# Local attention: the reciprocal lengths of q and k by ScalarE's square root and VectorE's reciprocal in place of GpSimd's power

## The edit

The sum of squares goes to a buffer `ss` of its own. ScalarE takes its square root into `root`, one step behind the projection (`lengths(i - 1)` after P of step i, the last one after T of step 6). VectorE clamps the root at 1e-12 and takes the reciprocal, in two linked instructions, ahead of its last multiplication. GpSimd's clamp and power of this stage are gone; its power in `ln_rstd` stays.

```diff
--- before.py
+++ after.py
@@ -1270,6 +1270,8 @@
         raw = s.sb("raw", [P, 3, HD])
         sq = s.sb("sq", [P, 3, HD])
         turned = s.sb("turned", [P, 3, HD])
+        ss = s.sb("ss", [P, 3, H])
+        root = s.sb("root", [P, 3, H])
         rn = s.sb("rn", [P, 3, H])
         gs = s.sb("gs", [P, FHC, QT])
         h2 = s.sb("h2", [P, FHC, QT])
@@ -1277,7 +1279,7 @@
         mv = s.sb("mv", [P, QB, 2])
         rstd = s.sb("rstd", [P, QB])
         names = ATT_SEMS + ("loaded init dve_step pool_step mv_ready rstd_ready xq_ready hs_ready a_done a_used d_done d_used "
-                            "raw_ready ss_ready rn_ready turned_ready qk_ready ").split()
+                            "raw_ready ss_ready root_ready turned_ready qk_ready ").split()
         q = {n: s.sem(n) for n in names}
         ps = s.banks()
         wqkv = W[:, F_QKV:F_QKV + 3 * HD].rearrange("p (w n) -> p w n", w=3)
@@ -1411,6 +1413,13 @@
                 @block.scalar
                 def _(act):
                     ar = a_ring()
+
+                    def lengths(i):
+                        act.wait_ge(q["ss_ready"], i + 1)
+                        if i >= 3:
+                            act.wait_ge(q["qk_ready"], i - 2)
+                        act.activation(root[:, i % 3, :], ss[:, i % 3, :], ACT.Sqrt).then_inc(q["root_ready"], 1)
+
                     for w, i in steps:
                         if w not in ("O", "X", "P", "T", "H", "G"):
                             continue
@@ -1437,6 +1446,10 @@
                         elif w == "G":
                             ins = act.activation(gs[:, i, :], bank, ACT.Gelu, bias=b1(1, i))
                         ins.then_inc(q["a_used"], 1)
+                        if w == "P" and i >= 1:
+                            lengths(i - 1)
+                        elif w == "T" and i == NI - 2:
+                            lengths(NI - 1)
                     if now:
                         att_scalar(act, q, ps, a, H, 1.0, T)
 
@@ -1457,11 +1470,6 @@
                             pool.wait_ge(q["qk_ready"], i - 2)
                         pool.tensor_tensor(t[:, :, 0:half], r[:, :, half:dh], bc(sn[:, 0:half].unsqueeze(1), [P, H, half]), ALU.mult)
                         pool.tensor_tensor(t[:, :, half:dh], r[:, :, 0:half], bc(sn[:, half:dh].unsqueeze(1), [P, H, half]), ALU.mult).then_inc(q["turned_ready"], 1)
-                        pool.wait_ge(q["ss_ready"], i + 1)
-                        step += 1
-                        pool.tensor_scalar(rn[:, i % 3, :], rn[:, i % 3, :], 1e-24, None, ALU.max).then_inc(q["pool_step"], 1)
-                        pool.wait_ge(q["pool_step"], step)
-                        pool.tensor_tensor(rn[:, i % 3, :], rn[:, i % 3, :], neghalf[:, 0:H], ALU.pow).then_inc(q["rn_ready"], 1)
 
                 @block.vector
                 def _(dve):
@@ -1479,7 +1487,7 @@
                         dve.wait_ge(q["a_used"], a_at[("P", i)])
                         if i >= 3:
                             dve.wait_ge(q["qk_ready"], i - 2)
-                        dve.tensor_reduce(rn[:, i % 3, :], sq[:, i % 3, :].rearrange("p (h d) -> p h d", h=H), AX.X, ALU.add).then_inc(q["ss_ready"], 1)
+                        dve.tensor_reduce(ss[:, i % 3, :], sq[:, i % 3, :].rearrange("p (h d) -> p h d", h=H), AX.X, ALU.add).then_inc(q["ss_ready"], 1)
 
                     tiles = [hn[:, b, :] for b in range(QB)]
                     wide = lambda t: t.rearrange("p (b c) -> p b c", b=QB)
@@ -1498,7 +1506,9 @@
                             ch.link(dve.tensor_tensor(raw[:, sl, :], raw[:, sl, :], turned[:, sl, :], ALU.add))
                             if i + 1 < NI:
                                 square_sum(i + 1)
-                            dve.wait_ge(q["rn_ready"], i + 1)
+                            dve.wait_ge(q["root_ready"], i + 1)
+                            ch.link(dve.tensor_scalar(rn[:, sl, :], root[:, sl, :], 1e-12, None, ALU.max))
+                            ch.link(dve.reciprocal(rn[:, sl, :], rn[:, sl, :]))
                             dve.tensor_tensor(r3, r3, bc(rn[:, sl, :].unsqueeze(2), [P, H, dh]), ALU.mult).then_inc(q["qk_ready"], 1)
                         elif w == "W":
                             dve.tensor_tensor(x1[:, :, :], R[:, bass.ds(last, QB), :], wide(dr.take(dve)), ALU.add).then_inc(q["d_used"], 1)
```

## What the kernel has to compute

```python
def l2norm(t):
    return t / jnp.clip(jnp.linalg.norm(t, axis=-1, keepdims=True), 1e-12)

def _layer(x, wqkv, qs, ksc, wo, lg, lb, w1, b1, w2, b2):
    h = shift_token(x)
    q, k, v = jnp.split(h @ wqkv, 3, axis=-1)
    q, k, v = (to_heads(q), to_heads(k), to_heads(v))
    q = l2norm(q) * qs
    k = l2norm(k) * ksc
    q, k = rotary_xpos(q, k)
    o = local_attention(q, k, v)          # softmax over the window
    x = x + o @ wo
    h = layernorm(shift_token(x)) * lg + lb
    a, g = jnp.split(h @ w1 + b1, 2, axis=-1)
    x = x + (a * jax.nn.gelu(g, approximate=False)) @ w2 + b2
    return x

for l in range(2):
    x = _layer(x, ...)
```

## Baseline

| | us |
|---|---|
| time, median of 3 runs | 3234.16 (3232.98 to 3236.32) |
| the profiled execution, its own time | 3235.31 |
| its span in the profile | 3233.5 |
| PE busy | 2285.8 (71%) |
| DVE (VectorE) busy | 2282.5 (71%) |
| ACT (ScalarE) busy | 1481.5 (46%) |
| POOL (GpSimd) busy | 1199.7 (37%) |
| the 64 sums of squares of this stage start at | 1588.8 to 2186.3 |

### Its profile

The page is one execution under the profiler, slowest core; times in us unless marked ns, Lnnn a source line. Parts: engine busy times, 40 slices in busy tenths (PEclk is TensorE's granted clock), DMA queues, the critical chain, the costliest instruction groups (busy, mean ns, idle before and its releaser), DMA issues. The chain is left out here.

```text
span 3233.5 us, 32810 instructions
## 1 busy us (share of the span) xinstructions
PE 2285.8 (71%) x10225; PEld 1431.9 (44%) x10238; DVE 2282.5 (71%) x3876; ACT 1481.5 (46%) x2328; POOL 1199.7 (37%) x1059
## 2 busy tenths in 40 slices
PE   3777677777777777648577767775987999955452
PEld 1333223232333233247355545554886766643342
DVE  3999899988999899866566646665655554454567
ACT  3555555556555555312234423442443444323563
POOL 2666566655666566620344314441000111110001
PEclk8878888887888788978788877888888999975796
DMA  1000000000000000010000000000100000000000
GB/s 51 1 1 14 3 0 0 13 0 3 0 13 0 9 1 0 0 33 20 24 1 1 0 22 0 0 0 0 42 1 7 7 7 0 7 1 0 1 1 13
DMA packets 8177, 24.06 MB, mean 7 GB/s; under 512 B 1168, under 2 KB 2960, under 8 KB 7440
## 3 DMA queue, kind: packets, MB, share of 16 engines
q1 hardware_dynamic: 8048, 22.63, 2.2%
HBM read 21.58 MB, written 1.05 MB: 7 GB/s over the span
## 5 line engine op out<-in xcount | busy, mean ns | idle before, releaser
L458 POOL TENSOR_TENSOR m_hc<-m_h,m_Cs 128x512 f32<-128x512 f32 x512 | 691.7, 1352 | 476.7 <-DVE m_h L421 458.0
L531 PE MATMUL m_ps<-m_hc,ident 128*128 128x512 f32 x1024 | 637.6, 712 | 15.6 <-DVE m_y L427 13.2
L421 DVE TENSOR_TENSOR_SCAN m_h<-m_dA,m_ps 128x512 f32<-128x512 f32 x512 | 618.0, 1208 | 1.1 <-ACT m_dA L479 1.0
L509 PE MATMUL m_ps<-m_S,sel 96*128 96x512 bf16 x512 | 231.3, 455 | 296.2 <-DVE m_h L421 175.5
L414 DVE TENSOR_TENSOR m_ps<-m_ps,m_dtu 128x512 f32<-128x512 f32 x512 | 356.2, 696 | 89.9 <-PE m_ps L509 48.4
L479 ACT ACTIVATE m_dA<-m_dt,m_A 128x508 f32<-128x508 f32 x512 | 356.2, 717 | 123.8 <-DVE m_h L421 67.8
L531 PEld LDWEIGHTS m_ps<-m_hc,ident 128*128 128x128 f32 x1024 | 232.4, 230 | 182.4 <-issue 111.7
L509 PEld LDWEIGHTS m_ps<-m_S,sel 96*128 96x128 bf16 x512 | 54.7, 108 | 569.4 <-DVE m_h L421 276.5
L471 ACT COPY m_Cs<-m_ps 128x512 f32<-128x512 f32 x256 | 148.1, 579 | 302.2 <-PE m_ps L509 301.7
L1596 PE MATMUL q_ps<-q_junk,q_bits 128*128 128x256 bf16 x800 | 120.1, 310 | 119.1 <-DVE q_junk L1631 119.1
L732 DVE TENSOR_REDUCE cross_mx<-cross_ps 128x4 f32<-128x512 f32 x96 | 65.8, 686 | 127.2 <-PE cross_ps L652 127.2
(11 more groups left out here) (347 smaller groups left out, 5056.3 us busy)
## 6 DMA issues: line engine op xcount, KB each, us to landing
cross_ctq<-in_ctx SPq DMA_DIRECT2D x8, 512.0 KB, 4.1
f_W<-in_f_w SPq DMA_DIRECT2D x2, 1604.0 KB, 6.2
w_W<-in_c_w SPq DMA_DIRECT2D x1, 3072.0 KB, 9.7
m_taps<-in_mamba_taps SPq DMA_DIRECT2D x4, 512.0 KB, 4.3
m_Wp<-in_mamba_w SPq DMA_DIRECT2D x4, 507.0 KB, 3.6
c_selst<-in_sel SPq DMA_DIRECT2D x1, 1536.0 KB, 11.4
X<-in_x SPq DMA_DIRECT2D x1, 1024.0 KB, 4.8
cross_mrow<-in_mask_r SPq DMA_DIRECT2D x4, 256.0 KB, 4.4
```

Source lines behind the costliest of these rows:

```text
L421: dve.tensor_tensor_scan(h[:, g % 3, :], dA[:, g % 6, :], term(g), 0.0, ALU.mult, ALU.add).then_inc(q["scan_done"], 1)
L458: pool.tensor_tensor(hc[:, g % 6, :], h[:, g % 3, :], Cs[:, g // MC % 3, :], ALU.mult).then_inc(q["hc_done"], 1)
L509: return pe.matmul(ps[:, bank, :], k["sel"][:, r * P:(r + 1) * P], S[:, f % 2, :], start=True, stop=True)
L531: pe.matmul(ps[:, g % MC, :], ident[:, :], hc[:, g % 6, :], start=(i < MC), stop=(i >= NK - MC)).then_inc(q["acc_done"], 1)
```

## Timing with the edit

Run time went up by 1.1%.

The changed kernel takes 3271.13 us (median of 6 runs, 3258.10 to 3277.76) against 3233.38 us for the kernel before (6 runs): a ratio of 1.011, 95% interval 1.0088 to 1.0132. It is slower by 37.8 us. The forecast was 3253 us, between 3238 and 3274: the right direction, with about half of the size.

What follows compares the result with a forecast made beforehand. No engine was taken as full: eight steps per quad pass in order through ScalarE, GpSimd, VectorE and TensorE. 3234 us plus 27 for table loads minus 8 for shorter waits gave 3253 us, between 3238 and 3274.

Steps and rivals of the forecast that it cites:

- Table loads: ScalarE, quads with feed-forward: six extra loads of 1.283 us each, one hidden; 4.5 us left per quad, 27 us over six.
- I take these two as equal: VectorE, each step: up to 0.3 us returned by quieter GpSimd set against 0.36 us for added clamp and reciprocal.
- the balance: VectorE, each step: faster last multiplication against added clamp and reciprocal, taken as equal.
- Shorter waits: VectorE's waits for GpSimd's power (8.5 us) and turned halves queued behind GpSimd's work (24.4 us): 8 us gained.
- the credit: The 8 us subtracted for VectorE waiting less on GpSimd's power and the turned halves.
- The first quads of the layers: The two quads without gelu, said to change little; no size given.
- root and gelu share a table: ScalarE, rival: square root and gelu use one table; with GpSimd's gains, near 3216 us; chance of faster 0.07.
- the loads would fall wholly into ScalarE's waits: ScalarE, rival: extra table loads hide in its waits; with GpSimd's gains, near 3216 us; chance of faster 0.07.
- this way: Strongest opposing case: loads avoided or hidden, GpSimd returning 8.5 us and about half of 24.4; near 3216 us, faster 0.07.

## Looking back

### Why the direction was right and the size was not

**The cause.** The changed kernel is 37.8 us slower for two reasons. The main one is ScalarE's table loads. Its square root needs a table of its own; alternating with gelu and exp it brings six more loads of 1.283 us to each of the six quads with feed-forward, and VectorE waits for the gelus behind them. Square roots of a constant, added to the kernel before and read by nobody, cost 34.8 us by themselves. The other is VectorE's clamp and reciprocal: added idly to the kernel before, they cost 19.3 us. Against both stands a gain from GpSimd's lost power, 4.0 us when the root is made an Identity, which needs no further table, and the pair is taken out. The two costs hide each other in part, as together they would come to 50 us and not to 37.8. Taken away one after the other from the changed kernel, the loads give back 22.8 us (root as Identity), then the pair 19.0 us: 22.8 + 19.0 - 4.0 = 37.8 us. Added in the other order the loads are 34.8 us, and pair and lost power together the last 3.0 us. Both sums are right; neither share belongs to its part alone.

**Table loads, right in kind and near in size.** The prediction counted six extra loads in a quad with feed-forward, took the one at the quad's start for hidden, and charged 4.5 us a quad for the other five, 27 us in all. The timeline has the eight loads of a quad at the places foreseen. The one at the start is indeed free: with the late three roots without a table and the early ones kept, the kernel stood at +10.2 us, no higher than the +15.0 us of the kernel with no root table at all. The one ahead of the last row, which was charged too, is nearly free: VectorE was ready for it 0.04 us before its root. From the first gelu to the last scaled row the loads add 5.0 us a quad to the kernel before, close to the 4.5 foreseen, and 2.6 us beside clamp and reciprocal, which fill part of the wait. So the 27 us forecast stand between the two measured prices, 34.8 us alone and 22.8 us beside the pair. That the two could overlap was not in the prediction.

**The step that failed: "I take these two as equal".** The prediction set VectorE's added 0.36 us a step against up to 0.3 us that a quieter GpSimd would give back to VectorE's last multiplication, and entered zero. That multiplication did fall, from 989 to 740 ns. But the two operations ahead of it on the same row rose from 687 to 818 and from 740 to 819 ns, so that 39 ns a step came back. What slows VectorE is GpSimd's turning, which stayed, and not its power. In the trace before, 38 of the 64 last multiplications ran beside a turning and took 1.17 to 1.21 us, while the 98 row operations that ran beside GpSimd's clamp or power and no turning took 0.68 to 0.69 us. Without the power the turning comes earlier and meets the other two operations: 28 and 26 of their 64 ran beside one, where it had been 6 and 18. The Trainium skill, "GPSIMD Engine Reference", section "1. Specifications", says that GpSimd shares its SBUF interfaces with VectorE, with contention for VectorE instructions that have two SBUF inputs. These three have two, and the trace agrees for the turning, not for the power. The added pair was also dearer than the row of a reciprocal by itself (182 ns) told: 272 + 203 ns. In kernels without the extra loads the pair measured +19 us, where the balance stood at 0; the 39 ns that came back are 2.5 us over 64 steps.

**Shorter waits, credited with 8 us.** VectorE's wait for the length fell from 8.5 to 1.3 us, that for the turned halves from 24.4 only to 19.5 us. The third step's turning stands behind the layer norm's power, which stayed: VectorE waits 2.84 us there before and after alike. At the end 4.0 us were left of the credit. GpSimd had been busy 147.4 us with clamp and power; removing them without any replacement, ScalarE's root and VectorE's pair gone too, gained 8.0 us. Against the forecast, balance and credit together stood at -8 us and measured +15.0 us without the extra loads and +3.0 us on top of them. This is too low by 11 to 23 us, while the 27 us for the loads missed by 4 to 8 us either way.

**The first quads of the layers** were said to change little. In the profiled pair they became 2.9 us shorter each (69.43 to 66.56 us), having a new table only at start and end. Only 1.3 us of this lies in the steps (32.3 to 31.0 us from the first product with the table to the last scaled row); the rest lies in the attention behind them, which the change leaves alone. With clamp and reciprocal added idly to the kernel before, the same quads took 66.3 us, though their steps took the same 32.2 us. So those 2.9 us are not to be credited to the change as a whole. The quads with feed-forward became 4.6 to 5.7 us longer.

**The rivals.** That root and gelu share a table is refuted by the loads between them. That the loads would fall wholly into ScalarE's waits is refuted by the 34.8 us that the added idle roots cost the kernel before. The time given for this way, 3216 us, is also 3 us above what its own terms make (3234 - 8.5 - 12.2 = 3213 us). That ScalarE standing in line for the sums of squares costs the time is bounded at about 4 us by the kernel without any lengths.

**What stays open.** One combination was not run: the square roots with their tables, but without VectorE's clamp and reciprocal. It would give the pair's price beside the loads; that the pair fills the waits for the gelus is read from the timelines. By the stage's length in one execution each, the loads cost 17.0 us in the changed kernel (694.4 less 677.4) and 30.5 us in the kernel before (698.1 less 667.6), against 22.8 and 34.8 us by the medians. Executions of one kernel differ: the kernel before took 3230 to 3236 us beside the changed one and 3216 to 3235 us beside the experiments. Where they differ was seen only in part, as each kernel has the trace of one execution. Differences of 4 to 5 us between two kernels are near this spread, the 4.0 us of gain among them.

### What to carry to other kernels

Before a function moves to ScalarE, write down the order of its table functions around the new place: a root of 0.21 us between two gelus brings two loads of 1.28 us, and one table load at a place where the engine waits anyway costs nothing that can be seen. Price an engine's relief by what its work holds up, not by its busy time (147 us of GpSimd's were worth 8 us), and do not take tiny additions to VectorE for free (0.475 us busy a step, 0.30 us at the end). When two added costs stand in the same stretch, one may hide in the waits of the other: 34.8 and 19.3 us apart did not make 54 us together. When contention is to be credited, ask which of the neighbour's instructions causes it, and whether that one goes away or only moves.

### What the runs showed of the hardware

- VectorE's operations on two SBUF tensors take about 0.69 us alone and up to 1.2 us while GpSimd turns a row (128x256 multiplications); beside its 128x8 power (1.67 to 2.06 us each) they took 0.68 to 0.69 us, as alone. A 128x8 clamp on VectorE that took 0.16 us alone took up to 0.68 us, and all 14 above 0.5 us ran beside a turning. Removing GpSimd's power left the mean sum of the three row operations at 2427 ns (2416 before).
- In these traces a table load starts right behind the ScalarE instruction ahead of it, before the wait of the one that needs it: in the kernel before, the exp's load in the first quad with feed-forward starts at 1701.71 us, and its exp at 1705.54 us. In the changed kernel no gap over 30 ns stands on either side of a load in this stage where nothing else was waited for.
- In one execution of the changed kernel with the root made an Identity the first quad took 65.92 us in the first layer, at a granted clock of 0.81, and 69.40 us in the second, at 0.75. The attention behind the steps of these quads took 25.6 us with clamp and reciprocal added idly to the kernel before (clock 0.81 over the quad) and 28.7 us in the kernel before (0.77). A difference of 3 us between single quads is not yet a difference between kernels.
